# Banded attention: softmax denominators spread by a DVE shuffle, and the bf16 splitting of q and k moved from POOL to DVE

### What is the reference?

```python
x = jnp.transpose(mask, (0, 2, 1))
qkv = x @ w_in.T + b_in
q, k, v = jnp.split(qkv, 3, axis=-1)          # 8 heads of 8 channels
scores = jnp.einsum('bqhd,bkhd->bhqk', q, k) / jnp.sqrt(d)
band = jnp.abs(idx[:, None] - idx[None, :]) <= 64
scores = jnp.where(band[None, None], scores, neg)
attn = jax.nn.softmax(scores, axis=-1)
o = jnp.einsum('bhqk,bkhd->bqhd', attn, v).reshape(n, t, e)
o = jnp.transpose(o @ w_out.T + b_out, (0, 2, 1))
y = jax.nn.relu(o) * encodings
out = jnp.einsum('nit,io->not', y, w_ct) + b_ct[None, :, None]
```

### What was edited?

The denominators are spread over the 32 rows of each head by a lane shuffle on DVE, straight from bO into a new tile `den`, ahead of the copy of bO; the product with the selection matrix `seld` on PE (`sums`) is gone, with the waits ahead of it. ACT's logarithm reads `den` in place of `m0`. The two subtractions per tile (`rest`) are issued by DVE in place of POOL: in the slots of b = 1, after the second and after the sixth of the eight reductions.

```diff
                 pe.wait_ge(xn_s, i + 1)
-                after(pe, ln_s, 4 * i - 9)
                 after(pe, r0_s, 2 * i)
...
 
-            def sums(u):
-                pe.wait_ge(o_s, u + 1)
-                nc.tensor.matmul(m0[:, :], seld[:, :], Os[:, :], start=True, stop=True).then_inc(den_mm, 1)
-
             def out_project(i):
...
                         combine(i - 1)
-                    if n == 2 and not first:
-                        if b == 1 and has_tile(t, k, 2):
-                            pe.wait_ge(r0_s, 2 * (i + 3))
-                        else:
-                            after(pe, ln_s, 2 * (u - 1))
-                        sums(u - 1)
                     if n == 6 and has_next_unit(t, k):
...
             def inverse_sums(u):
-                act.wait_ge(den_mm, u + 1)
+                act.wait_ge(den_s, u + 1)
                 after(act, on_s, u)
-                nc.scalar.activation(lD[:, :], m0[:, :], ACT.Ln).then_inc(ln_s, 1)
+                nc.scalar.activation(lD[:, :], den[:, :], ACT.Ln).then_inc(ln_s, 1)
                 act.wait_ge(ln_s, 2 * u + 1)
...
 
+            def rest(i, j):
+
+                src, dst, done = ((r0, r1, r1_s), (r1, r2, r2_s))[j]
+                dve.wait_ge(part_s[j], i + 1)
+                after(dve, part_s[j + 1], i)
+                nc.vector.tensor_tensor(dst[:, :].rearrange("p (w t) -> p w t", w=2),
+                                        src[:, :].rearrange("p (w t) -> p w t", w=2), parts[:, :, j, :],
+                                        ALU.subtract).then_inc(done, 1)
+
             def take_v(i, p):
...
                 dve.wait_ge(pv_mm, GROUPS * (u + 1))
-                after(dve, den_mm, u)
                 after(dve, on_s, u)
+                after(dve, ln_s, 2 * u - 1)
+                dve.sem_inc(held, 1)
+                nc.vector.stream_shuffle(den[:, :], bO[:, :], [D8] * 32).then_inc(den_s, 1)
                 nc.vector.tensor_copy(Os[:, :], bO[:, :]).then_inc(o_s, 1)
 
             def divide(u, b, i):
                 dve.wait_ge(ln_s, 2 * (u + 1))
+                dve.wait_ge(o_s, u + 1)
                 after(dve, out_mm, i)
...
                             normalise(i + 2)
+                        if n in (1, 5) and b == 1 and has_tile(t, k, 2):
+                            rest(i + 2, n // 4)
                 if b == 1 and (not isinstance(t, int) or i >= 1):
...
             pool.wait_ge(zeroed, ZEROED)
-
-            def rest(i, j):
-
-                src, dst, done = ((r0, r1, r1_s), (r1, r2, r2_s))[j]
-                pool.wait_ge(part_s[j], i + 1)
-                after(pool, part_s[j + 1], i)
-                nc.gpsimd.tensor_tensor(dst[:, :].rearrange("p (w t) -> p w t", w=2),
-                                        src[:, :].rearrange("p (w t) -> p w t", w=2), parts[:, :, j, :],
-                                        ALU.subtract).then_inc(done, 1)
 
...
                 u, i, b, p = 4 * t + k, 2 * t + k // 2, k % 2, k // 2
-                if b == 1 and has_tile(t, k, 2):
-                    rest(i + 2, 0)
-                    rest(i + 2, 1)
                 if has_next_unit(t, k):
                     split_max(u + 1)
                 if b == 0 and (not isinstance(t, int) or i >= 1):
                     times_ctx(i - 1, 1 - p, t - 1 + p)
 
-            rest(0, 0)
-            rest(0, 1)
             split_max(0)
-            rest(1, 0)
-            rest(1, 1)
             slot.engine = pool
```

More of the change, by code:

```diff
@@ L980, in banded_attention @@
         Os = sb("b_Os", [P, 2 * KEYS])
+        den = sb("b_den", [P, 2 * KEYS])
         lD = sb("b_lD", [P, 2 * KEYS])
@@ L1024, in banded_attention @@
         o_s = sem("b_o")
-        den_mm = sem("b_den_mm")
+        den_s = sem("b_den")
         ln_s = sem("b_ln")
@@ L1260, in _ @@
             run_slots(slot)
-            last = UNITS - 1
-            pe.wait_ge(ln_s, 2 * last)
-            sums(last)
             out_project(TILES - 1)
@@ L1436, in _ @@
             take_v(0, 0)
+            rest(0, 0)
+            rest(0, 1)
             norm(1)
@@ L1441, in _ @@
             take_qk(1)
+            rest(1, 0)
+            rest(1, 1)
             slot.engine = dve
```

### Where does the old version spend its time?

One profiled execution on the slowest core, in us unless ns is written; L12 is line 12 of the kernel. 1 busy time (PEld: TensorE's weight loads), 2 busy tenths in 40 slices (PEclk: granted clock), 3 DMA queues, 4 the chain that ended last, 5 costly groups with the idle time before them and its releaser, 6 DMA issues. The chain is left out here.

```text
span 2087.4 us, 50763 instructions
## 1 busy us (share of the span) xinstructions
PE 1580.1 (76%) x17893; PEld 1053.4 (50%) x17893; DVE 1120.8 (54%) x2596; ACT 863.7 (41%) x1913; POOL 445.4 (21%) x742
## 2 busy tenths in 40 slices
PE   4899989999999648888887888888887462175553
PEld 3677767777777524444444444444444241053431
DVE  4878677686786424444454455554443489711110
ACT  4665555555565214444444444444444331010100
POOL 1221112111211111211222222112221000154543
PEclk9999999999999869999999999999999655555555
DMA  4000000000000022212122122222221410053444
GB/s 127 2 3 3 3 3 3 3 3 3 3 3 3 19 61 68 67 56 62 59 65 64 58 66 66 66 66 66 66 66 37 148 54 27 17 117 92 94 92 116
DMA packets 79162, 104.22 MB, mean 50 GB/s; under 512 B 11808, under 2 KB 72416, under 8 KB 74208
## 3 DMA queue, kind: packets, MB, share of 16 engines
q1 hardware_dynamic: 71328, 91.75, 14.7%
q0 software_dynamic: 7680, 10.33, 2.6%
HBM read 74.56 MB, written 30.89 MB: 51 GB/s over the span
## 5 line engine op out<-in xcount | busy, mean ns | idle before, releaser
L1288 ACT ACTIVATE b_PT<-b_bS 128x384 f32<-128x384 f32 x512 | 246.4, 489 | 382.3 <-PE b_bS L1179 377.7
L1390 DVE TENSOR_REDUCE b_nm<-b_bM 128x2 f32<-128x384 f32 x512 | 262.0, 551 | 97.0 <-PE b_bM L1156 84.5
L1151 PE MATMUL b_bM<-b_band,b_identb 128*128 128x384 bf16 x512 | 176.5, 345 | 78.0 <-DMA b_QS<-b_scratch 45.0
L1398 DVE COPY b_Os<-b_bO 128x512 f32<-128x512 f32 x64 | 44.3, 691 | 307.7 <-PE b_bO L1192 307.7
L1174 PE MATMUL b_bS<-b_band,b_identb 128*128 128x384 bf16 x512 | 175.5, 343 | 8.2 <-DMA b_QS<-b_MT 6.1
L1156 PE MATMUL b_bM<-b_KS,b_QS 72*128 72x192 bf16 x1024 | 175.5, 253 | 0.0
L1179 PE MATMUL b_bS<-b_QS,b_KS 128*128 128x192 bf16 x1024 | 174.3, 253 | 0.0
L650 DVE SCALAR_TENSOR_TENSOR a_y<-a_zp,a_cw,a_y 128x256 f32<-128x256 f32 x336 | 143.5, 486 | 32.1 <-ACT a_zp L451 30.9
L1192 PE MATMUL b_bO<-b_PT,b_VA 128*32 128x192 f32 x2048 | 146.8, 361 | 5.3 <-ACT b_PT L1288 0.5
L319 PE MATMUL a_L<-a_Ti,a_AL 64*64 64x64 f32 x3072 | 114.9, 229 | 44.1 <-ACT a_oq L525 27.8
L319 PEld LDWEIGHTS a_L<-a_Ti,a_AL 64*64 64x64 f32 x3072 | 104.7, 143 | 62.3 <-issue 62.3
(11 more groups left out here) (200 smaller groups left out, 3147.2 us busy)
## 6 DMA issues: line engine op xcount, KB each, us to landing
b_KS<-b_scratch SPq DMA_DIRECT2D x96, 192.0 KB
b_QS<-b_scratch SPq DMA_DIRECT2D x96, 192.0 KB
b_scratch<-b_parts SPq DMA_DIRECT2D x64, 192.0 KB, 2.4
e_wgu<-in_w_gu SPq DMA_DIRECT2D x48, 192.0 KB, 2.7
e_rows<-e_hw SPq DMA_DIRECT2D x32, 152.0 KB, 1.8
e_wdn<-in_w_dn SPq DMA_DIRECT2D x48, 96.0 KB, 2.9
b_ctx<-in_ctx SPq DMA_DIRECT2D x32, 128.0 KB, 2.0
e_acc<-x_residual SPq DMA_DIRECT2D x2, 2048.0 KB, 12.3
```

The lines of the kernel that those rows point to most:

```text
L1151: nc.tensor.matmul(o[:, 0:2 * SPAN].rearrange("p (h k) -> p h k", h=2), identb[:, :], band[:, qt:qt + 1, :].to_broadcast([P, 2, SPAN]), st ...
L1288: nc.scalar.activation(PT[n % 4][:, :, :].rearrange("p h t -> p (h t)"), bS[n % 2][:, 0:2 * SPAN], ACT.Exp).then_inc(exp_s, 1)
L1390: nc.vector.tensor_reduce(nm[:, qt, 2 * hp:2 * hp + 2], bM[n % 2][:, 0:2 * SPAN].rearrange("p (h k) -> p h k", h=2), AX.X, ALU.max, negate ...
```

### How long did it take before?

| what | value |
|---|---|
| median of three runs | 2090.98 us |
| the profiled execution | 2089.21 us, span 2087.4 us |
| PE, DVE, ACT, POOL busy over the span | 76%, 54%, 41%, 21% |
| stretch 1000 to 1300 us (attention): PE, DVE, ACT, POOL busy | 250.98, 148.32, 139.97, 61.85 us |
| granted TensorE clock in that stretch | 0.96 |
| stretch 1600 to 1700 us (end of attention, start of the experts): granted clock | 0.61 |

### Faster or slower?

Run time went up by 3.6%.

The changed kernel took 2167.53 us (median of four, 2164.69 to 2169.05), against 2091.15 us before in the same comparison: a ratio of 1.0365, 95% interval 1.035 to 1.0381, or 76 us more. The profiled execution took 2167.01 us, span 2165.2 us.

What follows compares the result with a forecast made beforehand. The prediction took one loop per attention tile, second unit to turn plus stacking-DMA tail, as the bound: 0.9 + 0.5 to 1.0, about 1.7 us, times 30 is 50 us more, hence 2142 us, range 2108 to 2175.

Steps and rivals of the forecast that it cites:

- PE's idle time for the split maxima: In each tile's second attention unit, PE's 2.24 us wait before the turn lies on the loop that sets the period.
- The second subtraction: Ahead of DVE's last two reductions: 3.7 us from cast to turn instead of 2.75, plus perhaps half a microsecond.
- The first subtraction: In the unit that counts, it waits for ACT's cast, holds the third reduction, loses the product's saving and about 0.5 us more.
- 1.7 was forecast: Per attention tile: 0.9 us plus 0.5 to 1.0 us gives about 1.7 us, times 30: 50 us slower.
- The tail from the turn to the next tile's unit: From PE's turn to the stacking DMA's landing: about 16.5 us of the 26.7 us period; PE savings elsewhere only lengthen waiting.
- The rival: In attention, PE's own work closes the loop, 64 products of 1.05 us come off: about 2045 us; faster had chance 0.13.

### Why the direction and the main cause were right and two steps failed

The main cause of the 76 us: the second subtraction stood in DVE's fixed order ahead of the last two of eight reductions, and it has to wait for a cast that ACT ends at 1112.29 us. So the reductions, the split and PE's turn of the split maxima (its transposing product) wait for that cast too. Moved behind those reductions, all else of the change kept, the kernel took 2058.54 us, 1.1% under the kernel before (ratio 0.9887) where the change is at 1.0365.

- That PE's idle time for the split maxima is what counts, once per tile, and would grow. Right: 2.24 us before, 3.56 us after, in each tile; the subtractions alone on DVE gave 3.6 us and 2137.14 us (ratio 1.0255).
- The second subtraction was sized at 3.7 us from the cast to the turn, with up to half a microsecond more for the split beside DVE's division, against 2.75 us before. Measured 4.07 us: POOL's first cast took 0.46 us beside the division.
- The first subtraction was to use up in that unit what the missing product saves, and 0.5 us more. The sum came out: ACT's second cast starts 7.02 us after the unit's first product, where it was 6.45 us. But the step failed, and the sum came out by luck. With the subtractions alone on DVE, the product still on PE, the second cast starts after 6.81 us (median of the tiles between 1000 and 1400 us), 0.4 us later and not the 1.5 us later that the step asks for. With the shuffle alone, the product gone and POOL subtracting, it starts after 6.63 us: it is the shuffle ahead of the reductions that uses up the 1.05 us of the product, and 0.2 us more. The forecast had priced the shuffle and given it no place in this path.
- With the rest that is 11.70 - 9.81 = 1.9 us per tile, where 1.7 was forecast. The subtractions alone add 1.7 us per tile (median 11.49 us from first product to turn), and 31 times that is 52 of their 53 us.
- The tail from the turn to the next tile's unit was taken as fixed by the DMA, so that nothing else would count. This step failed too. Before, it has a mean of 17.1 us between 1000 and 1400 us, with a wait for the stacking DMA inside in most tiles; after, 18.2 us (in the tile shown 17.51 us, from 1116.36 to 1133.87), and PE waits for the DMA only 0.2 us in 400. (The forecast's own figures, 26.7 us less 9.81 us, give 16.9 us and not its 16.5 us; its result does not use this term.) PE's own work had grown into the slack and past it, and this is why 1.9 us per tile became about 2.4 over the whole stage (76 us over 31 tiles).
- Two terms made the tail grow that the sum had not. The shuffle stands ahead of the reductions at the head of each unit: over the stage PE's wait for them went from 31.6 to 89.8 us. With the shuffle alone the kernel took 2091.7 us (ratio 1.003): its waits for the reductions (70.1 us over the stage) and products slowed by a clock of 0.90 ate the 64 products of 1.05 us.
- And the clock: behind each of the 13 waits of 3.56 us between 1000 and 1400 us the granted clock fell (mean over the next 4 us 0.55). Behind the 15 waits of 2.24 us of the kernel before it fell nine times and stayed at 1.00 six times (mean 0.75), so the change made frequent what was there already. With three unread products inside the long wait it stayed at 1.00 there and the time fell to 2137.61 us, though not one dependence had become shorter; the mean tail went back to 17.3 us. The five large groups of products in attention (L1151, L1156, L1174, L1179, L1192) were busy 848.6 us before, 913.8 us after and 874.3 us with those products added. Of these 40 us of busy time about 24 us show in the time; PE's waits for the DMAs came back with them (9.5 us in 1000 to 1400 us, 0.2 us in the changed kernel).

The rival, that PE's own work sets the period and the kernel gets faster to about 2045 us, had its premise half right. PE's order does set the period once the DMA's slack is gone. But the saved products did not show, since the shuffle that replaced them held the reductions, and PE with them, for as long.

The Trainium skill, "TensorE: Matmul & The Clock Gate", section "HAM oscillation — how this bites in real kernels", describes products that start at half clock after each long wait for a DMA. This trace agrees for a wait for another engine: the clock fell behind all 13 waits of 3.56 us, though in the tile shown the products first ran at 1.00 (1116.30 to 1117.30 us) and then at 0.50 (1118.30 to 1120.30 us).

What stays open: how the 17 us that come only with both parts divide between the clock and the waits for DVE, and what decides whether the clock falls behind a wait of 2.24 us.

### What carries over to other kernels?

Work moved to an engine with spare time (DVE was 49% busy in 1000 to 1300 us) is priced by its place in that engine's program, not by its duration: ask what it waits for, and what stands behind it that somebody needs sooner. Each subtraction became faster (0.69 us for 1.155 us), and the two together still cost 53 us when they alone were moved, because the second brought its wait along. With the second behind the last reduction, the kernel with the whole change was 1.1% faster than the one before. When a wait of PE grows, look at the granted clock in the microseconds behind it too.

### What did the runs show of the hardware?

- The granted clock over the 4 us from each turn, in 1000 to 1400 us: behind the 13 waits of 3.56 us it fell each time, to means of 0.50 to 0.65 (half clock, 1.2 GHz, for most of it); behind the 15 waits of 2.24 us of the kernel before it fell nine times, to 0.50 to 0.67, and stayed at full clock (2.4 GHz) six times; with 2.20 us of unread products inside the longer wait it never fell.
- The shuffle alone, with no wait for the maxima over 2.3 us, showed 0.90 in 1000 to 1300 us: the clock also fell, to 0.50 or 0.61, behind seven waits of 1.67 to 1.69 us for the reductions. So the length of the longest wait is not all that counts.
- POOL's small operations get longer while DVE runs an operation that reads two f32 tiles of 128x512 from SBUF: in the changed kernel the cast at 1114.53 took 0.46 us beside the division, against 0.20 us for one beside none, and with the second subtraction behind the last reduction POOL's subtraction of 16 elements at 1046.51 took 0.68 us beside DVE's, against 0.22 us otherwise. The Trainium skill, "SBUF — State Buffer", section "SBUF: two separate sides", states that a DVE operation with two SBUF inputs holds a port pair for its whole length against a GpSimd operation that reads SBUF; these rows agree, and show some 0.3 to 0.5 us of it on the path to the turn.
